# Wo's halves split at later steps of the self attention, one low part of W2 behind the second norm, and one tile of the next unit in front of the turn of the maxima

### Which function is being tuned?

```python
# first layer: cross attention to ctx (2048 keys), then feed forward with gelu
x = x + mha(x, ctx; Wq, Wk, Wv, Wo)              # 16 heads of 32
x = x + (gelu(x @ W1 + b1) @ W2 + b2)            # W1 512x2048, W2 2048x512
# second layer: masked self attention, cross attention, feed forward, each with a norm
x = layernorm(x + mha(x, x; sa_*, mask), g1, be1)
x = layernorm(x + mha(x, ctx; ca_*), g2, be2)    # 2048 keys
x = layernorm(x + (relu(x @ w1 + b1) @ w2 + b2), g3, be3)
```

### Which lines change?

1. `wo0` and `wo1` leave the list behind product 9 of the side job. Their split (ScalarE) and low part (GpSimd) come at steps 5 and 7 of the self attention; before, both came at step 4, behind x6.
2. In the last layer's feed forward, the first low part of W2 on GpSimd waits for the end of the second norm (`closing.done`).
3. Where unit 0's tiles are made apart, the first tile of unit 1 goes in front of the turn of unit 0's maxima; the first steps of unit 0 carry one tile less in all. In the last attention TensorE waits for all maxima of unit 0 before that tile.

```diff
--- before.py
+++ after.py
@@ -291,7 +291,8 @@
 
 
     WIDE = 256
-    AFTER = {1: ["x2"], 3: ["x3"], 5: ["x4"], 6: ["wq0"], 7: ["x5"], 8: ["wq1"], 9: ["x6", "wo0", "wo1"], 11: ["x7"]}
+    AFTER = {1: ["x2"], 3: ["x3"], 5: ["x4"], 6: ["wq0"], 7: ["x5"], 8: ["wq1"], 9: ["x6"], "late": ["wo0", "wo1"], 11: ["x7"]}
+    LATE_STEPS = (5, 7)
     ITEMS = ["w0", "w1", "x0", "x1"] + [item for items in AFTER.values() for item in items]
     BEFORE = 4
     PRODUCTS = 16
@@ -368,6 +369,9 @@
 
     def items_after(self, n):
         return [self.ITEMS.index(item) for item in self.AFTER.get(n, [])]
+
+    def late(self, step):
+        return [self.ITEMS.index(self.AFTER["late"][self.LATE_STEPS.index(step)])] if step in self.LATE_STEPS else []
 
     def items_now(self, engine, count, hold):
 
@@ -909,15 +913,15 @@
     assert not ending or not masked and NS == 16 and G == 4
     APART = int(bool(AHEAD or ending))
     PIECE_BEHIND = (2, 4, 7, 10)
-    uses = [("tile", 0, n) for n in range(NS) if not APART] + [("turn", 0)]
-    to_come = [(u, n) for u in range(1, UNITS) for n in range(NS)]
+    uses = [("tile", 1, 0), ("turn", 0)] if APART else [("tile", 0, n) for n in range(NS)] + [("turn", 0)]
+    to_come = [(u, n) for u in range(1, UNITS) for n in range(NS)][APART:]
     done = {"values": 0, "sums": 0}
     plan = []
     for u in range(UNITS):
         plan.append([])
         for k in range(KB):
             actions = []
-            for kind in ["tile"] * (u == 0 and k < LEAD) + FILL[k]:
+            for kind in ["tile"] * (u == 0 and k < LEAD - APART) + FILL[k]:
                 if kind == "tile" and to_come:
                     actions.append(("use", len(uses)))
                     uses.append(("tile", *to_come.pop(0)))
@@ -1115,6 +1119,9 @@
             for u in range(UNITS):
                 if side:
                     side.sync(sp, sum(fill["steps"][u * KB:(u + 1) * KB]))
+                    for i in [i for k in range(KB) for i in side.late(u * KB + k)]:
+                        if i + 2 < len(side.ITEMS):
+                            side.load(sp, i + 2)
                 if u + SLOTS < UNITS:
                     sp.wait_ge(t_ready, 2 * (u + 1) * KB)
                     load(u + SLOTS)
@@ -1172,6 +1179,8 @@
                 for p in range(PAIRS):
                     if side:
                         side.gpsimd(pool, fill["steps"][u * KB + p])
+                        for i in side.late(u * KB + p):
+                            side.low(pool, i)
                     if p < ADDED and (KB == 3 or (u, p) != (LAST, PAIRS - 1)):
                         pool.wait_ge(exp_done, 2 * (u * KB + 2 * p + 2))
                         n = u * ADDED + p
@@ -1199,6 +1208,8 @@
                         divide(u // TILE_UNITS - 1)
                 if side:
                     side.gpsimd(pool, fill["steps"][u * KB + KB - 1])
+                    for i in side.late(u * KB + KB - 1):
+                        side.low(pool, i)
             if side:
                 side.gpsimd(pool, fill["end"])
             pool.wait_ge(o_done, KT - 1)
@@ -1350,7 +1361,9 @@
                     first_tile(n)
                     if n in PIECE_BEHIND:
                         ending.tensor(pe, 1)
-            for i in range(1 if APART else NS + 1):
+            if ending:
+                pe.wait_ge(first_done, NS)
+            for i in range(2 if APART else NS + 1):
                 use(i)
                 if side and i < NS:
                     side.tensor(pe, fill["tiles"][i])
@@ -1460,6 +1473,8 @@
                     exps(u, k)
                     if side:
                         side.scalar(act, fill["steps"][u * KB + k])
+                        for i in side.late(u * KB + k):
+                            side.split(act, i)
                         if k == 1 and u > 0:
                             values_out(u - 1)
                     if k == SUMS_STEP + 1 and u > 0:
@@ -1567,7 +1582,7 @@
                 dve.wait_ge(first_done, NS)
             if APART:
                 split_maxima(0)
-            for i in range(0 if APART else NS):
+            for i in range(1 if APART else NS):
                 use(i)
                 if side:
                     side.vector(dve, fill["tiles"][i])
@@ -1979,6 +1994,8 @@
             for i in range(WP):
                 hi, lo = split_parts(2 * i + 1)
                 pool.wait_ge(w2_hi_done, i + 1)
+                if closing_norm and i == 0:
+                    pool.wait_ge(closing.done, tiles)
                 nc.gpsimd.tensor_tensor(lo, feed.place(2 * i + 1), hi.bitcast(F32), ALU.subtract).then_inc(w2_done, 1)
                 if side and 2 <= i < 2 + Pieces.BEFORE:
                     side.low(pool, i - 2)
```

### What did one profiled run look like?

One profiled execution on the slowest core, in us unless ns is written; L12 is line 12 of the kernel. 1 busy time (PEld: TensorE's weight loads), 2 busy tenths in 40 slices (PEclk: granted clock), 3 DMA queues, 4 the chain that ended last, 5 costly groups with the idle time before them and its releaser, 6 DMA issues. The chain is left out here.

```text
span 832.0 us, 11580 instructions; the slowest of 8 cores (820.0 to 832.0 us)
## 1 busy us (share of the span) xinstructions
PE 739.3 (89%) x4419; PEld 512.8 (62%) x4419; DVE 441.0 (53%) x652; ACT 382.2 (46%) x714; POOL 417.6 (50%) x236
## 2 busy tenths in 40 slices
PE   4999999689999999987999798779797999995994
PEld 3888887554444444335999686546675666553883
DVE  2345442477877888615343223444577676316553
ACT  4422322025666666664643331345333666663651
POOL 4311001156889778892445284554433667782440
PEclk9999999879999999998999999699896999998898
DMA  6998778940333321302651355750899082002520
GB/s 179 275 283 168 192 181 113 252 120 5 87 91 91 91 72 23 98 2 68 198 166 37 126 191 89 168 149 1 190 215 197 11 189 102 1 2 89 165 89 30
DMA packets 56172, 99.77 MB, mean 120 GB/s; under 512 B 6054, under 2 KB 31526, under 8 KB 53030
## 3 DMA queue, kind: packets, MB, share of 16 engines
q1 hardware_dynamic: 56108, 98.95, 47.2%
HBM read 76.45 MB, written 22.28 MB: 119 GB/s over the span
## 5 line engine op out<-in xcount | busy, mean ns | idle before, releaser
L1189 POOL TENSOR_TENSOR attn_pair<-attn_prob 128x768 f32<-128x768 f32 (+1 forms) x98 | 198.4, 2032 | 85.6 <-ACT attn_prob L1414 66.1
L1414 ACT ACTIVATE attn_prob<-attn_ps_t 128x384 f32<-128x384 f32 (+1 forms) x384 | 181.2, 524 | 110.9 <-PE attn_ps_t L1267 107.0
L1500 DVE TENSOR_REDUCE attn_mx<-sums 128x1 f32<-128x1024 f32 x132 | 157.9, 1216 | 57.2 <-PE sums L1218 56.5
L1267 PE MATMUL attn_ps_t<-attn_early_q_st,attn_early_k_st 99*128 99x384 f32 (+1 forms) x512 | 138.7, 363 | 10.4 <-ACT attn_prob L1414 7.2
L1267 PEld LDWEIGHTS attn_ps_t<-attn_early_q_st,attn_early_k_st 99*128 99x128 f32 x512 | 82.0, 195 | 105.6 <-ACT attn_prob L1414 86.6
L1218 PE MATMUL sums<-attn_early_k_st,attn_early_q_st 96*128 96x512 f32 x264 | 88.3, 429 | 0.7 <-DVE attn_mx L1500 0.7
L1982 POOL TENSOR_TENSOR ff_w_lo<-feed_attn,ff_w_hi 128x1024 fp32r<-128x1024 f32 x16 | 41.0, 2563 | 46.3 <-ACT ff_w_hi L1922 46.3
L1962 DVE TENSOR_TENSOR ff_h_lo<-ff_h,ff_h_hi 128x384 fp32r<-128x384 f32 (+1 forms) x32 | 31.9, 998 | 57.9 <-ACT ff_h L1936 57.9
L741 ACT ACTIVATE ctx_t_hi<-ctx_ps_y,columns 128x512 fp32r<-128x512 f32 (+1 forms) x36 | 24.3, 677 | 81.6 <-PE ctx_ps_y L686 68.7
L277 POOL MEMSET attn_early_k_st<- 3x4096 f32 (+1 forms) x4 | 17.5, 4364 | 86.1 <-DVE ctx_t_lo L780 80.3
L780 DVE SCALAR_TENSOR_TENSOR ctx_t_lo<-ctx_ps_y,columns,ctx_t_hi 128x512 fp32r<-128x512 f32 (+1 forms) x36 | 26.2, 735 | 63.9 <-ACT ctx_t_hi L741 63.9
(11 more groups left out here) (261 smaller groups left out, 1474.7 us busy)
## 6 DMA issues: line engine op xcount, KB each, us to landing
attn_early_k_st<-k_hi SPq DMA_DIRECT2D x64, 256.0 KB, 8.1
k_hi<-ctx_t_hi SPq DMA_DIRECT2D x32, 256.0 KB, 6.2
k_lo<-ctx_t_lo SPq DMA_DIRECT2D x32, 256.0 KB, 7.6
attn_early_k_st<-k_lo SPq DMA_DIRECT2D x32, 256.0 KB, 7.8
feed_attn<-in_L_xattn_W SPq DMA_DIRECT2D x16, 512.0 KB, 6.0
feed_attn<-in_L_xattn_w SPq DMA_DIRECT2D x16, 512.0 KB, 3.9
piece_stage<-in_ctx SPq DMA_DIRECT2D x8, 512.0 KB, 4.4
ctx_x<-in_ctx SPq DMA_DIRECT2D x3, 1024.0 KB, 10.1
```

Source lines behind the costliest of these rows:

```text
L1189: nc.gpsimd.tensor_tensor(pair[:, pair_slot(n), :], prob[:, slot_of(u, 2 * p), :], prob[:, slot_of(u, 2 * p + 1), :], ALU.add).then_inc(pa ...
L1267: mm = nc.tensor.matmul(to, k_slot(slot)[0:ROWS, g, k * P:(k + 1) * P], q_st[0:ROWS, slot, g * queries:(g + 1) * queries], start=True, sto ...
L1414: nc.scalar.activation(prob[:, slot_of(u, k), j * BANK:(j + 1) * BANK], ps_t[:, j, 0:BANK], ACT.Exp, scale=SCALE).then_inc(exp_done, 1)
L1500: nc.vector.reduce_max(mx[:, u % 2, n:n + 1], tile, AX.X).then_inc(s_done, 1)
```

### How fast was the old version?

| | before |
|---|---|
| runs | 834.37, 834.87, 858.9 us |
| profiled execution | 833.69 us, span of its slowest core 832.0 us |
| spans of the cores | 820.0 to 832.0 us |
| TensorE busy | 739.3 us (89%) |
| VectorE busy | 441.0 us (53%) |
| ScalarE busy | 382.2 us (46%) |
| GpSimd busy | 417.6 us (50%) |

### Faster or slower?

The edit saved 0.67% of the run time.

The changed kernel takes 830.36 us (median of 6 runs), the kernel before 836.54 us beside it: the ratio is 0.9933, with a 95% interval of 0.9907 to 0.9960. That is 5.6 us less, between 3.3 and 7.8 us. (The ratio is taken from the fast executions alone, and each of the two medians includes one slow execution, so it is not the ratio of the medians.) The forecast was 8.4 us less, so the direction was right and the size too large; the time itself lies in the range that was given, close to its upper end of 831 us.

A forecast was written before the change was run, and what follows sets the result against it. Each core was taken as one long chain of stages, where removing a wait that holds TensorE shortens the span. 4.9 - 0.6 + 2.1 + 2.0 = 8.4 us off 834.9 gave 826.5 us, between 822.5 and 831.

The forecast's parts named there:

- the sum: Whole kernel: 4.9 - 0.6 + 2.1 + 2.0 = 8.4 us taken off 834.9 us.
- ScalarE stands 5.07 us for the load of Wo's second half, so 4.9 us go: Self attention: with splits at steps 5 and 7 the load lands behind other work, so TensorE's 4.89 us idle goes.
- Of the second split I give back 0.6 us: Self attention, step 7: a ScalarE split of 1.06 us is new there and costs about 0.6 us.
- In the norm 2.1 us go: Second norm: VectorE's first centring takes 2.87 us beside GpSimd's W2 low part, 0.74 alone; delaying that part saves 2.1 us.
- One tile into each hole, 1.0 us each: Starts of first and last attention: a tile fills TensorE's idle 2.27 and 4.02 us before the turn, saving 2.0 together.
- The forecast of the other side: Whole kernel: late pair sums and divisions of units 2 and 3, W2 collision and delayed turn undo all gain: 837 us.

### Why was the prediction right in direction and too large in size?

**Main cause.** The change brings 5.6 us where 8.4 were forecast, because moving Wo's two halves shortened the self attention by 1.6 us on the median core (from 44.5 to 42.9 us, from unit 1's maxima to the norm; 2.2 us with this part of the change alone) and not by the 4.3 us that the sum gave it. The kernel with this part alone took 1.7 us less, but the interval (ratio 0.9946 to 1.0013) reaches from 4.5 us less to 1.1 more, so it is the stretches that show it. The wait that was to go did go. What took its place is a collision of GpSimd with VectorE, which the forecast did not have (1.8 us more between the maxima of units 2 and 3 on the median core), and on some cores a wait for keys, with a lower clock behind it, that the old wait had hidden. The front tiles at the two starts fell short by another 0.9 us together.

**"ScalarE stands 5.07 us for the load of Wo's second half, so 4.9 us go."** Right as a mechanism: the split comes later, the load has landed by then, and from unit 1's maxima to unit 2's the median core takes 14.1 us instead of 18.1. The term fails in its length: 4.0 us on the median core and nothing on one, since the cores differ, from 13.1 to 18.7 us. TensorE makes unit 3's first tile in step 4, and on some cores its keys have not landed. Before the change this cost nothing. Timeline of core 0 of the kernel before:

```profile
542.40 1.62 PE L1218 MATMUL sums<-attn_k_st,attn_q_st 96*128 96x384 f32 x4 [3.00 <-DMA attn_k_st<-k_hi]
...
546.41 1.06 ACT L361 ACTIVATE attn_wo_hi<-piece_stage 128x1024 fp32r<-128x1024 f32 x1 [4.91 <-DMA piece_stage<-in_L_xattn_sa_ow]
...
548.96 1.02 ACT L1419 ACTIVATE attn_q_st<-sums 3x1024 fp32r<-3x1024 f32 x1
```

TensorE waits 3.00 us for keys, and the maxima of unit 2 are still put in place 18.05 us after those of unit 1, as on core 1 (18.14 us), which waits for none: ScalarE was held until 546.41 anyway. With Wo's halves put back and the rest of the change kept, a core waited even 4.38 us for these keys, and its stretch was 18.2 us, as on a core that waited for none. Core 7 of the changed kernel:

```profile
542.22 1.62 PE L1229 MATMUL sums<-attn_k_st,attn_q_st 96*128 96x384 f32 x4 [3.59 <-DMA attn_k_st<-k_hi]
...
545.83 0.60 ACT L1442 ACTIVATE attn_od_raw<-attn_ps_od 128x512 f32<-128x512 f32 x1 [6.05 <-PE attn_ps_od L1289]
```

It waits 3.59 us for keys, ScalarE now waits with it (6.05 us), and its stretch is 18.7 us: nothing gained. Core 3, with no wait for these keys, has 13.1 us; cores 6, 5 and 1, with 0.2 to 0.5 us of it, have 13.7 to 14.1 us, core 4 with 1.66 has 14.1, core 0 with 2.02 has 15.7 and core 2 with 3.39 has 17.0 us. With unit 3's tiles moved behind step 4 no core waited for these keys, and six of eight cores lay at 12.2 to 12.3 us.

The wait is not all of it on the three slowest cores. Behind it TensorE's granted clock fell there, and on core 4 it did not. From the start of unit 3's first tile to unit 2's maxima core 7 took 7.2 us at a mean clock of 0.59 of full speed, core 2 took 6.4 us at 0.73 and core 0 took 6.5 us at 0.74, each a mix of the clock's two levels (1.2 and 2.4 GHz). Core 3 took 4.7 us and core 4 took 5.2 us, both at 1.00. So of the 5.6 us that core 7 takes more than core 3, some 2.5 go with the lower clock. Before the change ScalarE's wait for the load of Wo covered this too: on core 0 the clock was 0.61 from 543 to 550 us, behind the wait for keys, at no cost to the stretch.

The profile of before had core 2, with no wait for keys in this stretch, so the sum took its best case for every core. In that profile SyncE issued the first load of unit 3's keys 1.7 to 2.0 us after unit 1's maxima on cores 1, 2 and 3, which had no wait, and 4.0 to 4.4 us after them on cores 0, 4, 6 and 7, which waited 1.0 to 3.0 us.

**"Of the second split I give back 0.6 us."** This is the term that failed most: what the late splits and low parts cost in the self attention. The stretch from unit 2's maxima to unit 3's grew by 1.8 us (7.9 to 9.7), and the reason was not ScalarE's split but GpSimd's: the low part of the first half, 2.39 us, moved from step 4, where it ran at 551.96 us on core 1 while ScalarE stood for the load, to 560.42 us, the moment when VectorE cuts unit 3's maxima. Two operations of 0.17 us took 2.23 and 2.19 us. With ScalarE's splits left in place and only GpSimd's low parts moved, both took 0.17 us and the stretch 7.6 us on all eight cores. The forecast had seen this very thing in the norm, and named a delay of the pair sums and divisions as the risk, but it didn't lay GpSimd's shifted operation beside VectorE's list in the self attention.

The Trainium skill, "SBUF — State Buffer", section "Who interferes with whom", says that VectorE and GpSimd share a pair of ports, that this is an exclusive lock, and that a VectorE instruction with two SBUF inputs contends with a GpSimd instruction that reads SBUF. The traces agree: the centring (two full rows in) and the two cuts (two inputs in SBUF) started 0.02 to 0.19 us behind the start of GpSimd's operation and ended 0.02 to 0.6 us behind its end, while reciprocals with one input ran on beside it (two of 128 x 128 took 1.75 us beside a low part on core 1 of the changed kernel, 1.76 us alone).

**"In the norm 2.1 us go", since W2's low part no longer runs beside the centring.** Right: 3.65 to 1.52 us from the first centring to the second on every core. Starting W2's low part later delayed nothing: from the second norm's second centring to the last norm's first it takes 57.77 us in both kernels.

**"One tile into each hole, 1.0 us each"** (a tile of unit 1 in TensorE's idle time in front of the first turn of the maxima, at the starts of the first and the last attention). Right in kind, 0.6 and 0.5 us in size: the price of the saved tile was too high. The tile was priced with the rate at the start of the attention, where four matmuls took 1.91 us. The one that is saved is the last of the extra tiles, three to four steps later, when TensorE is leaving the lower of its clock's two levels: in the kernel before, core 1, the granted clock is 0.54 of full speed from 174 to 187 us (that is near 1.2 GHz) and 1.00 (2.4 GHz) from 189 to 200 us. In step 4 of the first attention four tile matmuls took 1.71 us before, and the two that are left take 0.99 us: 0.7 us less. At the full rate a pair takes 0.63 us. In both starts TensorE had stood idle for some microseconds in front of it.

**The forecast of the other side** (837 us, with pair sums and divisions late, W2's low part in the way of VectorE's next subtractions and the front tile in the way of the turn) did not come: the turn followed the front tile at once, and the subtractions beside W2's low part kept their 0.85 us for two. Late pair sums did come, on three of eight cores: on cores 1, 3 and 7 unit 3's pair sum started 5.5 to 6.1 us after its maxima instead of 4.85, and the stretch from there to the norm took 19.1 to 19.6 us instead of 18.4. That GpSimd's parts would stand in the way of VectorE's cuts, which cost 1.8 us on the median core, it did not say.

With the first half's split and low part put back to step 4 and only the second half moved, the stage took 39.7 us instead of 42.9 on the median core, and the kernel 829.2 us (ratio to the kernel before 0.9911, interval 0.9876 to 0.9947). The stretch shows where most of the missing gain was; the kernel's time, whose interval overlaps that of the whole change (0.9907 to 0.9960), does not show a difference between the two.

That the measured time fell into the range of 822.5 to 831 us is in part luck: the largest term, the self attention's 4.3 us, came out at 1.6, and of what took the rest only the late pair sums were among the ways to lose that the forecast named.

### What carries over to other kernels?

A wait that ends last hides the others. Before its whole length is booked as gain, look on every core for what would have ended second, here the keys, with up to 3 us of wait inside the old 5 us, and the lower clock behind that wait. When work moves to another place in one engine's list, its counterpart on another engine moves too: lay a moved GpSimd operation beside VectorE's list, above all beside small operations on the way to the next stage, since each of those can lose a whole GpSimd operation. And move only what waited: one of the two halves had no wait, and leaving it where it was made the stage 3.2 us shorter on the median core, 2.0 of them without the collision and about 0.9 because its split no longer stood on ScalarE in front of unit 2's maxima.

### What was not expected of the hardware?

Operations of 128 x 8 elements on VectorE, 0.17 us alone, took 2.2 us each, twice in a row: between the two a third one (0.17 us) slipped in, at 562.76 us, 0.02 us ahead of GpSimd's next operation, and the last one of the chain, which waits for it, then took 2.19 us beside that operation. The landing of the same key loads spread over several microseconds between the cores of one run, and the cores that had them late were not the same in the next: the wait for keys was 3.0 us on core 0 before and 3.6 us on core 7 after. Part of it is a late issue, as told above: in the kernel before, the cores whose first load was issued earliest had no wait. But in the changed kernel cores 2, 4 and 7 issued it at the same 4.3 to 4.4 us after unit 1's maxima and waited 3.4, 1.7 and 3.6 us. The rest of the cause stays open.

TensorE's granted clock fell behind some of these waits and not behind others: behind 2.0, 3.4 and 3.6 us in the changed kernel it did, behind 2.4 us on two cores of the kernel with only Wo's halves moved it stayed at 1.00. What decides it was not tried.
